# Relative-key products one head closer, and the second stream of expert blocks taken from the end, in a transformer layer with routed experts

## What was changed

The relative-key product runs 9 heads ahead instead of 10, so that it works on the other parity of heads than the key product beside it; its store to DRAM ("rw") moves from odd to even steps. The second stream starts at block 14 and goes down; its first expert is always the last one (7), so that its weights no longer wait for the routing. The weights of both first experts are loaded in 16 pieces for each array, with four in flight: first W1 of expert 0 after the last key product, then W2 of expert 0, then W1 of expert 7, all ahead of the scatter, and W2 of expert 7 after it. The buffer s_sb changes places with p_sb and bt_sb.

```diff
-R_AHEAD = 10
+R_AHEAD = 9
+FP = 16
...
-        if n % 2 == 1:
-            if n + R_AHEAD < NV:
-                order.append(("rw", (n + R_AHEAD) // 2, 0))
-        else:
+        if n % 2 == 0:
             m = n // 2
             if m + 2 < NU:
                 order.append(("rd", m + 2, 0))
+            if n + R_AHEAD < NV:
+                order.append(("rw", (n + R_AHEAD) // 2, 0))
...
+            s_sb = A(nc.sbuf_tensor("s_sb", [128, 2 * T], F32))
             p_sb = A(nc.sbuf_tensor("p_sb", [128, 2 * 2 * T], BF16))
             bt_sb = A(nc.sbuf_tensor("bt_sb", [128, 6 * ND], BF16))
-            s_sb = A(nc.sbuf_tensor("s_sb", [128, 2 * T], F32))
...
-        steps = [(n % 2) * NA + n // 2 for n in range(NB)]
+        steps = [n // 2 if n % 2 == 0 else NB - 1 - n // 2 for n in range(NB)]
...
+            def first_loaded(j):
+                for k in range(4):
+                    pe.wait_ge(s_wf[k], FP * 4 * (j + 1))
...
+            def first_weights(j, e):
+                w_in, cols = (w1_in, w1(j // 2, 0, 8)) if j % 2 == 0 else (w2_in, w2(j // 2, 0, 16))
+                for k in range(FP):
+                    if j > 0 or k >= 4:
+                        gp.wait_ge(s_wf[k % 4], FP * 4 * j + 16 * (k // 4))
+                    if j == 3 and k == FP - 8:
+                        for m in range(4):
+                            gp.wait_ge(s_pw[m], count(NU - 4 + m, 4))
+                    if j == 3 and k == FP - 4:
+                        gp.wait_ge(s_yr, NV)
+                    w = 16384 // FP
+                    gp.dma_start(out=cols[:, k * w:(k + 1) * w], in_=w_in[e * 128:(e + 1) * 128, k * w:(k + 1) * w]
+                                 ).then_inc(s_wf[k % 4], 16)
...
             bank_ready(gp, ("qk", NV - 1, len(key_chunks(NV - 1)) - 1))
-            for k in range(WP):
-                gp.dma_start(out=w1(0, 8 // WP * k, 8 // WP * (k + 1)), in_=w1_in[0:128, 16384 // WP * k:16384 // WP * (k + 1)]
-                             ).then_inc(s_wf[0], 16)
+            first_weights(0, 0)
             gp.wait_ge(s_av, len(grp_no))
-            for k in range(WP):
-                gp.dma_start(out=w2(0, 16 // WP * k, 16 // WP * (k + 1)), in_=w2_in[0:128, 16384 // WP * k:16384 // WP * (k + 1)]
-                             ).then_inc(s_wf[1], 16)
+            first_weights(1, 0)
+            gp.wait_ge(s_exp, NV)
+            first_weights(2, NE - 1)
...
             biases1(0)
             biases1(1)
-            weights1(1)
-            weights2(1)
+            first_weights(3, NE - 1)
```

More of the change, by code:

```diff
@@ L259, in build @@
         s_scat = sem("s_scat")
-        s_wf = [sem(f"s_wf{k}") for k in range(2)]
+        s_wf = [sem(f"s_wf{k}") for k in range(4)]
         s_w1 = [sem(f"s_w1{k}") for k in range(2)]
@@ L828, in vector_prog @@
             dve.tensor_tensor(same[:, 1:NA], eb[:, 1:NA], eb[:, 0:NA - 1], ALU.is_equal).then_inc(s_rt, 1)
-            dve.tensor_tensor(same[:, NA + 1:NB], eb[:, NA + 1:NB], eb[:, NA:NB - 1], ALU.is_equal).then_inc(s_rt, 1)
+            dve.tensor_tensor(same[:, NA:NB - 1], eb[:, NA:NB - 1], eb[:, NA + 1:NB], ALU.is_equal).then_inc(s_rt, 1)
             dve.wait_ge(s_rt, 27)
@@ L978, in second @@
                 q = n % 2
-                if n == 0:
-                    pe.wait_ge(s_wf[1], 16 * WP)
+                if n < 2:
+                    first_loaded(2 * n + 1)
                 else:
-                    pe.wait_ge(s_w2[q], 16 * WP * ((n + 1) // 2))
+                    pe.wait_ge(s_w2[q], 16 * WP * (n // 2))
                 pe.wait_ge(s_relu, 16 * n + 16)
@@ L1000, in tensor_prog @@
                 q = n % 2
-                if n == 0:
-                    pe.wait_ge(s_wf[0], 16 * WP)
+                if n < 2:
+                    first_loaded(2 * n)
                 else:
-                    pe.wait_ge(s_w1[q], 16 * WP * ((n + 1) // 2))
+                    pe.wait_ge(s_w1[q], 16 * WP * (n // 2))
                 pe.wait_ge(s_xb[n % 3], 32 * (n // 3 + 1))
```

## The program it belongs to

```python
x = x + attn(layernorm(x))        # 16 heads of 64, causal
#   att = q k^T / 8 + einsum('bhtd,tsd->bhts', q, embk[tril(t - s)])
#   att = softmax(att)
#   y   = att v + einsum('bhts,tsd->bhtd', att, embv[tril(t - s)])
#   ... y @ w_proj
x = x + ffn(layernorm(x))         # 8 experts, 1024 -> 2048 -> 1024
#   expert = argmax(softmax(tokens @ Wr + br))
#   out = (relu(tokens @ W1[e] + b1[e]) @ W2[e] + b2[e]) * max_prob
```

## Where the time went without the edit

| what | value |
|---|---|
| median of 3 runs | 2169.95 us (2167.77 to 2211.68) |
| profiled execution: its own time | 2194.49 us |
| span of its slowest core, the one in the profile (core 1) | 2192.9 us |
| spans of the cores 0 to 7 | 2123.9, 2192.9, 2163.2, 2181.2, 2142.2, 2110.6, 2135.6, 2114.1 us |
| busy: TensorE, weight loads, VectorE, ScalarE, GpSimd | 1700.7, 933.1, 746.2, 826.3, 239.8 us |
| 700 to 1100 us: TensorE, ScalarE, VectorE busy; granted clock; DMA share | 363.20, 217.01, 214.25 us; 0.54; 0.87 |
| 420 to 700 us: TensorE busy; granted clock; DMA share | 254.77 us; 0.57; 1.11 |
| 1600 to 1760 us: TensorE busy; granted clock; DMA share | 132.87 us; 0.92; 0.86 |
| idle before the first expert products (L1011), ended by xb_sb<-xs | 140.9 us in 2 waits |
| scatter of the tokens: first of 16 issues | at 1512.00 us |

### One profiled run, no edit

The page is one execution under the profiler, slowest core; times in us unless marked ns, Lnnn a source line. Parts: engine busy times, 40 slices in busy tenths (PEclk is TensorE's granted clock), DMA queues, the critical chain, the costliest instruction groups (busy, mean ns, idle before and its releaser), DMA issues.

```text
span 2192.9 us, 36813 instructions; the slowest of 8 cores (2110.6 to 2192.9 us)
## 1 busy us (share of the span) xinstructions
PE 1700.7 (78%) x11533; PEld 933.1 (43%) x11533; DVE 746.2 (34%) x1913; ACT 826.3 (38%) x1506; POOL 239.8 (11%) x266
## 2 busy tenths in 40 slices
PE   1999467899988999989898889812098709888897
PEld 0444123444444444445454445511065406555553
DVE  3221233454554555555555655612000100000011
ACT  1332245566664555555554645410022102121210
POOL 5000000000000000000000000003123403333331
PEclk9999555555565555555555655665599959989998
DMA  9217457999999999988687776593969999268630
GB/s 183 68 55 246 81 131 175 215 230 235 266 253 248 229 218 228 197 181 205 177 178 177 187 177 167 143 177 114 181 100 177 186 181 200 67 97 143 106 71 22
DMA packets 406875, 365.72 MB, mean 167 GB/s; under 512 B 282559, under 2 KB 323663, under 8 KB 398498
## 3 DMA queue, kind: packets, MB, share of 16 engines
q1 hardware_dynamic: 373682, 265.60, 52.4%
q0 software_dynamic: 33008, 97.77, 23.5%
HBM read 358.84 MB, written 151.79 MB: 233 GB/s over the span
## 4 chain that ended last, share of the span: by engine, by line
PE 64%; issue 8%; DMA 7%; another core or an unknown queue 6%; SPq 6%; ACT 4%; DVE 4%; POOL 1%; DVEq 0%; ACTq 0%; POOLq 0%
PE ps_s L1011 11%; PE ps_s L909 9%; PE ps_t L865 9%; PE ps_s L889 5%; PE ps_s L904 5%; PE ps_y L989 5%; PE ps_t L989 5%; SPq L522 5%; PE ps_y L925 4%; PE ps_s L948 4%; PE ps_y L933 3%; PE ps_s L884 3%; DMA bm<-p_sb 2%; DVE s_sb L732 2%
## 5 line engine op out<-in xcount | busy, mean ns | idle before, releaser
L601 ACT CAST prv_sb<-ps_s 128x512 bf16<-128x512 f32 (+3 forms) x448 | 240.1, 540 | 436.3 <-PE ps_s L904 378.1
L1011 PE MATMUL ps_s<-xb_sb,w_sb 128*128 128x256 bf16 x1920 | 248.7, 291 | 195.1 <-DMA xb_sb<-xs 140.9
L909 PE MATMUL ps_s<-k_sb,q_sb 64*128 64x512 bf16 (+3 forms) x640 | 314.6, 510 | 31.6 <-DVE mx_sb L732 30.1
L612 ACT ACTIVATE p_sb<-s_sb,mx_sb 128x128 bf16<-128x128 f32 (+15 forms) x256 | 308.3, 1204 | 74.4 <-DMA bm<-p_sb 40.9
L865 PEld LDWEIGHTS ps_t<-eye_sb,p_sb 128*128 128x128 bf16 x2176 | 191.0, 131 | 312.7 <-issue 312.7
L732 DVE CUSTOM_DVE_ANT_0 s_sb<-ps_s,rel_sb,mx_sb 128x512 f32<-128x512 f32 (+3 forms) x384 | 249.5, 650 | 206.3 <-PE ps_s L909 186.3
L865 PE MATMUL ps_t<-eye_sb,p_sb 128*128 128x128 bf16 x2176 | 282.6, 295 | 46.6 <-ACT p_sb L612 45.2
L640 ACT ACTIVATE hT_sb<-ps_s,b_sb 128x256 bf16<-128x256 f32 x240 | 99.0, 472 | 547.2 <-PE ps_s L1011 430.2
L1011 PEld LDWEIGHTS ps_s<-xb_sb,w_sb 128*128 128x128 bf16 x1920 | 196.3, 104 | 246.7 <-issue 213.8
L904 PE MATMUL ps_s<-ekr_sb,q_sb 64*128 64x512 bf16 (+3 forms) x448 | 245.0, 548 | 17.3 <-ACT prv_sb L601 16.2
L925 PE MATMUL ps_y<-v_sb,pt_sb 128*128 128x64 bf16 x2176 | 182.5, 236 | 52.1 <-ACT pt_sb L651 38.5
(11 more groups left out here) (123 smaller groups left out, 1220.8 us busy)
## 6 DMA issues: line engine op xcount, KB each, us to landing
rs<-prv_sb SPq DMA_DIRECT2D x72, 512.0 KB, 3.5
rel_sb<-rs SPq DMA_DIRECT2D x64, 576.0 KB, 5.1
bm<-p_sb SPq DMA_DIRECT2D x64, 576.0 KB, 5.4
xt_sb<-x SPq DMA_DIRECT2D x32, 512.0 KB, 4.9
x_spill<-xt_sb SPq DMA_DIRECT2D x16, 512.0 KB, 4.8
w_sb<-w POOLq DMA_DIRECT2D x8, 1024.0 KB, 29.4
xs<-fill_sb SPq DMA_DIRECT2D x30, 260.0 KB, 4.8
wqkv_sb<-w_attn POOLq DMA_DIRECT2D x24, 256.0 KB, 22.1
```

The costliest lines, as they stand in the source:

```text
L601: act.copy(prv(u, a, e), ps_s[k][:, 0:e - a]).then_inc(s_free[k], 1)
L612: act.activation(pw(u, 0, n), s_sb[:, u % 2 * T:u % 2 * T + n], AF.Exp, bias=neg_max(u, last), scale=-1.0, accum_out=sums(u)).then_inc(s_e ...
L909: pe.matmul(ps_s[k][:, 0:e - a], qT(u), kT(u, a, e), start=True, stop=True).then_inc(s_full[k], 1)
L1011: ins = pe.matmul(ps_s[m // 2 % 4][:, m % 2 * 256:m % 2 * 256 + 256], w1(q, kk, kk + 1)[:, m * 128:(m + 1) * 128], xb(n)[:, kk * 256:(kk + ...
```

## On the chip

Run time went down by 3.8%.

The changed kernel took 2099.2 us in the median (2080.8 to 2143.4, four runs), the kernel before on the same chip 2181.3 us. The ratio is 0.9615 with a 95% interval of 0.949 to 0.9741: faster, by 84 us at that ratio.

A forecast was written before the change was run, and what follows sets the result against it. TensorE was taken to bound the kernel where attention is long, busy 363 of 400 us. Savings of 65 + 25 + 15 + 20 = 125 us off 2169.95 gave 2045 us, range 1975 to 2120.

The forecast's parts named there:

- I keep 65 us: Attention from 700 us on: of about 98 us gross, 65 us stays after waits for copies of transposed weights; earlier heads nothing.
- the gross count: Attention from 700 us: up to 0.40 us per product pair, two pairs a head, some 122 heads, about 98 us.
- 25 us for transposing reads: Between attention and experts: L522's transposing read, 35.8 us behind 16 MB of queued weights, would take 5 to 10 us.
- 15 us for an earlier first expert product: Before the first expert product: small pieces shorten the 81.6 us wait, less pacing of three weight arrays before the scatter.
- 20 us for a shorter hole at a later block: Expert stage: the 59.0 us hole ended by an xb_sb transfer shrinks about 20 us, as end blocks use the loaded expert.
- The strongest way to no gain: Attention and scatter: halves do not run side by side and paced pieces cancel the freer reads' gain; about 2150 us.
- Its other half: Before the experts: the paced pieces hold up the scatter by what the freer reads give back; no separate size given.

## Looking back

### Why the prediction held, and which of its terms were wrong

The prediction gave 2045 us, from 1975 to 2120, and the kernel took 2099.2. It counted 125 us: 65 in attention and 60 behind it. Measured as means of the eight cores, attention gave 101.5 us and all that lies behind it 10.8 us; the slowest core, which sets the time, gained less.

**The main cause.** The key product and the relative-key product beside it use 64 of TensorE's 128 rows each. With nine heads ahead in place of ten they lie on opposite halves of the rows and start together, where the second used to start 0.40 us after the first. With this part of the change alone the kernel took 2087.2 us against 2194.1 (ratio 0.957, 0.946 to 0.968), no worse than the whole change (0.962, 0.949 to 0.974). With the whole change but the products on the same half again, and the DRAM transfers left where the change puts them, the last key product went from a mean of 1319.9 us back to 1428.9. The Trainium skill (TensorE: Matmul & The Clock Gate, Part 3: Packing small matmuls — row/col tiling) says that products placed on different row groups of the array run at the same time, with starts about 4 ns apart, shown there for groups of 32 rows; the trace agrees for halves of 64 rows: from 700 to 1100 us on core 5, 122 of the 158 pairs start within 0.01 us of each other, where before, on core 1, none of 136 started within 0.2 us. The product's own lead of nine or ten heads changes with the half and was not tested apart from it.

**Attention: right mechanism, a term missing.** The step "I keep 65 us" took 0.40 us for each of two pairs a head in the later heads, about 98 us, and subtracted a third for copies of transposed weights that would no longer hide; earlier heads were left at nothing. The loss came: the value products' wait from 700 to 1100 us grew from 24.1 to 73.6 us, and the DMA share from 0.87 to 1.04. Earlier heads did gain little: counted by key products, head 144 of 256 began 10.8 us earlier (a mean of 737.5 to 726.7 us), so about 91 of the 101.5 us came behind it, where 65 were kept. What the sum left out is the granted clock: from 700 to 1100 us it rose from 0.54 to 0.77, with 0.79 when the halves were changed alone and 0.55 when they were put back. What the shared start gives at an unchanged clock is seen where both kernels had 0.50 throughout, on core 1 from the first key product of head 144 to that of head 148 (busy time and count of TensorE, weight loads, VectorE, ScalarE and GpSimd, then clock, DMA share, GB/s), first before the change, then after it:

```profile
737.75:756.90 19.15, 18.28 (x130) 9.36 (x128) 10.98 (x32) 11.07 (x18) 0.00 (x0) 0.50 1.00 235
```

```profile
742.34:759.55 17.21, 15.45 (x131) 9.04 (x129) 10.80 (x32) 10.74 (x18) 0.00 (x0) 0.50 1.08 264
```

The same four heads took 4.79 us each before and 4.30 after: 0.49 us a head, not the 0.80 of the gross count. As an estimate from these two rows, 0.49 us for each of the 112 heads from 144 on makes 55 us, near the 65 that were kept; the other 36 us or so would then go with the clock. No run separates the two.

**Behind attention: the step that failed.** The prediction added 25 us for transposing reads that no longer queue behind bulk weights, 15 us for an earlier first expert product and 20 us for a shorter hole at a later block. The first two terms together were near the truth for that point in time: the first expert product came 32.5 us earlier after the last key product (166.7 to 134.2 us). Of their parts, the last transposing read ended 58 us after the last key product before, on core 1, and 46 us after it now, on core 5, so 12 us and not 25; the 5 to 10 us that the prediction estimated for the read came from no row, and TensorE still waited 23.2 and 12.0 us for the last two. The routing had its token positions at 1387 us, but the paced pieces kept GpSimd from issuing the scatter until 1417, 30 us; and the token transfers behind the scatter, now without an expert's whole load ahead of them, brought 35 us back (77.0 to 41.8 us from the scatter to the first expert product).

What failed was to count this as time off the end. The third block may need weights of its own, and these did not come forward. On core 5 GpSimd, still pacing the second expert's pieces, issued their load 10 us after the first block's products had made room for it, where it was 0.8 us before; and from the issue to the third block's first product it was 72 us in place of 34, with the DMA engines full (share 1.27 against 0.98) but moving 103 GB/s against 148. Why they moved less is not shown. So the earlier start was met by a wait there: of the 32.5 us, 3.4 were left at the third block's first product (a mean of 214.9 to 211.5 us after the last key product). Waits that ended with a weight load rose from a mean of 2.9 to 31.0 us, and the waits for token transfers went from 62.6 to 68.1 where 20 us less were forecast. Undoing the small pieces alone took the early start and the wait away together (166.0 and 1.5 us) and gave 2116.2 us, not told apart from the whole change. With all later loads left out, the early start (161.5 to 135.8 us) was kept nearly whole: 625.0 us from the last key product to the end, against 649.7 with the halves alone and the same loads left out; with the loads it was 713.3 against 717.0.

**The slowest core.** The third of these terms, the shorter hole, was also read from one core only, the slowest of one execution. Taking the second stream from the end gives the loads other steps on every core, since each has its own token counts. In the profiled executions core 1, the slowest before, gained 191 us (2192.9 to 2001.6) and core 5, the fastest before, 14 (2110.6 to 2096.9), which made it the slowest. From slowest to slowest, the last key product gave 111.1 us (1427.0 to 1315.9), the way to the first expert product 19.0 (162.0 to 143.0), and the expert stage took 34.1 back (603.9 to 638.0): 96 us in all. With the second stream going upward in the otherwise changed kernel, core 5 fell to 2013.3 us and core 1 rose to 2054.2, but the mean of the expert stage stayed (580.4 against 579.1 us). The order moves waits between cores and does not remove them.

The strongest way to no gain, halves that do not run side by side, did not come about. Its other half, that the paced pieces hold up the scatter by what the freer reads give back, came in part: they held it up by 30 us, more than the 12 us of the reads, but the token transfers behind it were 35 us shorter.

### What to carry to other kernels

Where two matmuls of 64 rows stand side by side in a stream bound by TensorE, look at which partitions they use: a lead changed by one head put them on opposite halves and took 4% off the whole kernel. An earlier start of a stage that is fed by loads is worth only as much as the loads behind its first blocks come forward too; add up the time to the end of the stage, not to its first instruction. And where the work of each core depends on its data, compare means over the cores as well as the slowest, or a hole that changes cores looks like one that has gone.

### What the hardware showed that was not expected

The granted clock rose while TensorE's busy time fell: from 700 to 1100 us it was 0.54 with 363.20 us busy and 0.77 with 302.08 us busy. With the two products back on the same half it was 0.55 with 361.03 us busy. What TensorE did differently where the clock was higher was to run its products of 64 rows in pairs; that the pairs raise it is the nearest reading of these three rows, and how they would is not shown.
